# Gate products read from PSUM, ScalarE-normalised images, tanh gates and re-dealt steps in a convolution + mixture-of-experts kernel

## The chip, the cores and the metric

One Trainium2 chip, eight NeuronCores. The batch of 32 images is split, four images to a core, and no core talks to another. The metric is the device time in microseconds of the slowest core, median of several runs.

## What is computed (the reference, cut)

```python
# layer 0: fake-quantised 3x3 convolution, 64 -> 64 channels, 56x56 pixels, 32 images
ws   = max(mean(|w|), eps); qw = clip(round(w / ws), -1, 1)      # ternary weights
xs   = 127 / max(|x|) per channel over ALL images                # one maximum over the whole batch
y    = conv(round(x * xs) / xs, qw * ws) + bias
# layer 1: mixture of experts on the 56*56 pixels ("tokens") of each image
xn     = group_norm(y, 32 groups) * scale + bias
t      = tokens of xn
probs  = softmax(t @ Wg); two largest of E = 8, renormalised -> gates
ye_e   = (silu(t @ w1_e + b1_e) * (t @ w3_e + b3_e)) @ w2_e + b2_e   # 8 experts, I = 128
shared = (silu(t @ sw1 + sb1) * (t @ sw3 + sb3)) @ sw2 + sb2
out    = y + sum_e gates_e * ye_e + shared
```

## The kernel before

Each core first reads all 32 images once for the maximum of each channel (L771, L816; until some 93 us TensorE has nearly nothing to do). Then its four images follow one another.

An image lies as 128 partitions x 1568: 64 channels times two interleaved row parities, in `TILES = 4` tiles of `TN = 392` columns. The two parities are two token sets, `toka` and `tokb`. The mixture of an image is `STEPS = 36` **steps**: step k = 0 to 3 is the shared expert on tile k, the other 32 are tile by tile the eight routed experts (`tile_of`, `expert_of`). One step is:

- TensorE, `up_g` and `up_u` (the helper `up`, L1255): eight matmuls with tokens split in a high and a low part (weights `mw`), into two of three PSUM slots in rotation. `up_g(k)` waits for `h_done` of step k-2 and `up_u(k)` for `s_done` of step k-1, because they reuse those slots.
- ScalarE, `silu` (L697), PSUM to `s`; VectorE, `hidden` (L1025), `h = (u + b) * s` from PSUM.
- TensorE, `down` (L1294), `h` times `w2` into one of two PSUM banks `ye[k % 2]`; a bank is free when ScalarE has copied step k-2 out of it.
- ScalarE, `expert_out` (L709), PSUM to a ring `ye_sb` of 12 buffers, with the bias.
- `mix`: on VectorE (L1038 for the shared expert, L1049 for a routed one) or as `gate` on GpSimd (L542), the product with the token's gate `gb`; then `add` on GpSimd (L553) into `acc`.

Every engine's program is written out by hand, in the order of the steps, and each engine works strictly in that order; tables of step numbers (`AT_...` for images 1 to 3, `FIRST_...` for image 0) say after which step each piece of preparation of the NEXT image stands. `downs(p, k)` says which downs follow the ups of step k: from step 14 of image 0 on they are batched, two after every odd step (`BATCH_FROM`). `mix_at` puts VectorE's product of step k behind `hidden(k + 4)` (`LAG`), later in image 0, whose gates come late.

The preparation of image n during image n-1: convolution of image n+1 at the end of image n-1's steps (`conv`, L1120, 48 matmuls); `evac` (ScalarE, L614); statistics, mean, variance (L895 to L911; 1/sqrt by GpSimd's `std`, L520); `apply` (VectorE, L929) normalises into `xn`; `t_high` (ScalarE, L623) rounds `xn` into `tok`, `t_low` (VectorE, L939) writes the remainder into the other half; `route` and `logits` on TensorE; `top2` (twelve small VectorE instructions, L958 to L980); the exponential of the logit difference on GpSimd (`exp`, L526, four pieces); `gates` (eight small VectorE instructions, L987 to L1001); `gate_rows` transposes them on TensorE (L1210); ScalarE copies the rows to `gT`; SyncE stores `gT` to DRAM and loads it back broadcast over the partitions (`store_gates`, `load_gates`, L446, L452) into `gb`, a tile at a time. Image 0's own normalisation, tokens and gates stand at the head of its steps.

Two habits of this code matter below. The helper `top` sets a wait of VectorE for its own last instruction right behind that instruction, so that whatever stands next, related or not, waits too. And at an image's end TensorE runs `conv` tile 0, `down(34)`, `gate_rows` of the next image, `conv` tile 1, `down(35)`, `conv` tiles 2 and 3; before the last image there is no convolution left to stand between these.

```python
def top(n, j, ins):
    ins.then_inc(top_link, 1)
    dve.wait_ge(top_link, TOP_LINKS * n + j + 1)
...
conv(p + 2, [0]); down(p, STEPS - 2, STEPS); gate_rows(n)
conv(p + 2, [1]); down(p, STEPS - 1, STEPS + 1); conv(p + 2, [2, 3])
```

## Time and profile before

| what | value |
|---|---|
| median of 3 runs | 512.67 us (512.29 to 514.17) |
| the profiled execution's own time | 512.1 us |
| its span on the slowest core (core 4) | 510.6 us (cores 505.6 to 510.6) |
| TensorE busy over the span | 78% |
| VectorE | 70% |
| ScalarE | 50% |
| GpSimd | 44% |
| granted TensorE clock, mean | 0.988 on core 4 |

The span and the time around it (1.5 us) make the execution's time; the shares are means over stages with different limits, so the stages have to be looked at one by one. "Idle before" in a row is the time its engine stood still, and the name after the arrow is what ended it. The stages of core 4: maximum and weights to 93 us, first convolutions to 113.8, image 0 to 219.7, a convolution to 231.1, image 1 to 318.2, the last convolution to 329.6, image 2 to 416.2, image 3 from 420.3 to 503.9, and the tail.

### The profile page before, as it was taken

What the parts mean: (1) busy time and instruction counts of PE and PEld (TensorE: products, weight loads), DVE (VectorE), ACT (ScalarE), POOL (GpSimd) and SP (SyncE); (2) the same over time, 40 slices, a digit from 0 to 9 for tenths busy, and PEclk for the clock granted to TensorE, in tenths of its full rate; (3) what the DMA queues carried; (4) which work ended last, traced back from release to release, by engine and by line L of the source; (5) the groups of instructions that cost most, each with busy time, mean ns of one, the idle gap of its engine ahead of it and who ended that gap; (6) DMA issues with size and microseconds to landing.
All of it is one profiled execution on the core that took longest, in us unless ns stands there. A gap on an engine that the chain in (4) does not pass through costs nothing.

```text
span 510.6 us, 8271 instructions; the slowest of 8 cores (505.6 to 510.6 us)
## 1 busy us (share of the span) xinstructions
PE 399.2 (78%) x2102; PEld 291.7 (57%) x2102; DVE 356.6 (70%) x476; ACT 257.2 (50%) x360; POOL 226.5 (44%) x213
## 2 busy tenths in 40 slices
PE   0000003997999987899999999999999989999994
PEld 0000003995667554678767675876767647777662
DVE  2668968656687688875896878269867785555655
ACT  0010000554585554636786665367766655666663
POOL 6000000040140369682277587703955964276564
PEclk9999999997999999999999999999999999999999
DMA  7899899330003817619205350480062308306410
GB/s 216 286 337 320 284 294 322 129 104 1 1 1 88 174 47 160 142 41 234 83 3 126 84 140 0 112 182 1 1 143 79 65 24 198 72 1 143 124 37 16
DMA packets 12844, 61.46 MB, mean 120 GB/s; under 512 B 2816, under 2 KB 5504, under 8 KB 10624
## 3 DMA queue, kind: packets, MB, share of 16 engines
q1 hardware_dynamic: 10992, 59.01, 42.7%
q10 hardware_dynamic: 1808, 1.93, 1.3%
q8 instruction: 19, 0.31, 0.3%
q14 instruction: 25, 0.20, 0.2%
HBM read 54.91 MB, written 3.61 MB: 115 GB/s over the span
## 4 chain that ended last, share of the span: by engine, by line
PE 50%; DVE 16%; DMA 15%; issue 10%; ACT 4%; POOL 3%; DVEq 1%; SPq 1%; POOLq 0%; ACTq 0%
PE slot L1255 28%; PE ye L1294 14%; DMA amring<-in_x 12%; PE slot L1120 6%; DVE h L1025 4%; DVE amall L771 3%; ACT s L697 2%; DMA amring<-gates_d 2%; POOL acc L553 2%; DVE prod L1049 2%; POOL ew L526 1%; DVE mstage L1025 1%; PE ye L1189 1%; DVE tokb L939 1%; DVE st L895 0%
## 5 line engine op out<-in xcount | busy, mean ns | idle before, releaser
L1255 PE MATMUL slot<-toka,mw 128*128 128x392 f32 x576 | 208.9, 363 | 16.6 <-DVE h L1025 9.4
L1255 PE MATMUL slot<-tokb,mw 128*128 128x392 f32 x576 | 197.6, 343 | 0.0
L697 ACT ACTIVATE s<-slot,b_sb 128x784 f32<-128x784 f32 x144 | 131.4, 914 | 69.5 <-PE slot L1255 68.9
L1025 DVE SCALAR_TENSOR_TENSOR h<-slot,b_sb,s 128x784 f32<-128x784 f32 x108 | 111.5, 1032 | 75.6 <-ACT s L697 65.5
L1255 PEld LDWEIGHTS slot<-toka,mw 128*128 128x128 f32 x576 | 109.2, 190 | 69.1 <-issue 65.9
L553 POOL TENSOR_TENSOR acc<-acc,prod 128x392 f32<-128x392 f32 x80 | 85.3, 1066 | 117.9 <-DVE prod L1049 114.4
L1255 PEld LDWEIGHTS slot<-tokb,mw 128*128 128x128 f32 x576 | 109.8, 191 | 0.0
L1294 PE MATMUL ye<-h,w_sb 128*64 128x392 f32 x432 | 88.4, 513 | 0.9 <-DVE h L1025 0.7
L709 ACT ACTIVATE yes<-ye,b_sb 128x392 f32<-128x392 f32 x108 | 63.2, 587 | 39.0 <-PE ye L1294 35.3
L771 DVE TENSOR_REDUCE amall<-amring 128x1 f32<-128x1568 f32 x28 | 49.5, 1784 | 18.5 <-DMA amring<-in_x 18.0
L553 POOL TENSOR_TENSOR acc<-acc,pprod 128x392 f32<-128x392 f32 x44 | 48.7, 1107 | 9.0 <-POOL pprod L542 9.0
L514 POOL TENSOR_TENSOR mw<-mstage,mw 128x256 fp32r<-128x256 f32 x9 | 6.3, 739 | 91.9 <-ACT mw L671 91.9
L1025 DVE SCALAR_TENSOR_TENSOR mstage<-slot,b_sb,s 128x784 f32<-128x784 f32 x36 | 37.2, 1032 | 13.8 <-ACT s L697 9.7
L1294 PEld LDWEIGHTS ye<-h,w_sb 128*64 128x64 f32 x432 | 24.5, 136 | 33.4 <-issue 33.4
L1049 DVE TENSOR_TENSOR prod<-yes,amring 128x392 f32<-128x392 f32 x60 | 36.2, 613 | 6.4 <-DMA amring<-gates_d 2.7
L1223 PE MATMUL ye<-half_sb 128*128 128x128 f32 x68 | 9.8, 313 | 39.1 <-DVE amall L771 38.9
L1218 PE MATMUL ye<-wsum,half_sb 128*128 128x1 f32 x2 | 0.6, 346 | 45.1 <-DVE wsum L791 45.1
L542 POOL TENSOR_TENSOR pprod<-yes,amring 128x392 f32<-128x392 f32 x32 | 35.3, 1103 | 0.0
L634 ACT ACTIVATE q_own<-qtmp,magic_sb 128x784 fp32r<-128x784 f32 x6 | 5.6, 949 | 55.0 <-DVE qtmp L847 55.0
L1223 PEld LDWEIGHTS ye<-half_sb 128*128 128x128 f32 x68 | 9.5, 227 | 39.4 <-issue 39.4
L709 ACT ACTIVATE mstage<-ye,b_sb 128x392 f32<-128x392 f32 x36 | 21.1, 587 | 20.1 <-PE ye L1294 18.5
L1294 PE MATMUL ye<-mstage,w_sb 128*64 128x392 f32 x144 | 30.6, 503 | 0.8 <-ACT gT L591 0.8
(112 smaller groups left out, 355.9 us busy)
## 6 DMA issues: line engine op xcount, KB each, us to landing
amring<-gates_d SPq DMA_DIRECT2D x32, 784.0 KB, 9.8
amring<-in_x SPq DMA_DIRECT2D x29, 784.0 KB, 8.0
out<-acc SPq DMA_DIRECT2D x16, 196.0 KB, 2.1
xin<-in_x SPq DMA_DIRECT2D x3, 784.0 KB, 7.6
q_oth<-q_own SPq DMA_DIRECT2D x6, 391.5 KB, 5.3
amring<-in_x SPq DMA_DIRECT2D x3, 392.0 KB, 5.7
...
```

The lines of the kernel that those rows point to most:

```text
L514: pool.tensor_tensor(mw[:, e, :, 1, :], mstage[:, e], mw[:, e, :, 0, :].bitcast(F32), ALU.subtract).then_inc(mw_low, 1)
L542: pool.tensor_tensor(pprod[:], ye_sb[k % YE_RING][:], gb[t % 2][:, e - 1, :], ALU.mult).then_inc(mixed_p, 1)
L553: pool.tensor_tensor(acc[t][:], acc[t][:], product(p, k)[:], ALU.add).then_inc(acc_done, 1)
L697: act.activation(s_sb[k % 2][:], g_slot(k)[:, :, 0:TN], ACT.Silu, bias=b13_sb[:, expert_of(k), 0:1]).then_inc(s_done, 1)
L709: act.activation(ye_sb[k % YE_RING][:], ye[k % 2][:, 0:TN], ACT.Identity, bias=b2_sb[:, expert_of(k):expert_of(k) + 1]).then_inc(ye_read, 1)
L771: dve.tensor_reduce(amall[:, 0, i * AM_RING + j + 1:i * AM_RING + j + 2], amring[:, j, :], AX.X, ALU.max, apply_absolute_value=True).then_ ...
L1025: dve.scalar_tensor_tensor(h_sb[k % H_RING][:], u_slot(k)[:, :, 0:TN], b13_sb[:, expert_of(k), 1:2], s_sb[k % 2][:], ALU.add, ALU.mult).th ...
L1049: dve.tensor_tensor(product(p, k)[:], ye_sb[k % YE_RING][:], gb[t % 2][:, e - 1, :], ALU.mult).then_inc(mixed_v, 1)
L1120: ins = pe.matmul(conv_out[t], cw[:, k, hl, dx].rearrange("p a c -> p (a c)"), (q_own, q_oth)[k][n % 2][:, t * TR:(t + 1) * TR, dx:dx + W] ...
L1223: pe.matmul(ye[0][:, 0:P], half_sb[:], half_sb[:], start=True, stop=True)
L1255: ins = pe.matmul(out[:, a, 0:TN], mw[:, expert_of(k), w, part, :], tok[par][a][:, tokens(k)], start=start, stop=not start)
L1294: ins = pe.matmul(ye[k % 2][a * C:(a + 1) * C, 0:TN], w2_sb[:, expert_of(k), :], h_sb[k % H_RING][:, a, :], start=True, stop=True)
```

## The change

1. **Products straight from PSUM.** In images 1 to 3 every step that is VectorE's (20 of 36: the four shared and the even routed ones) has its product formed by `mix_direct` from the bank `ye`, bias and gate in one instruction, right behind the step that issues its down. `expert_out`, before for all 36 steps, remains for the 16 that are GpSimd's (GpSimd had 14). The bank of such a step is free when VectorE's product is done (`wait_bank`).
2. **Normalising.** `affine` computes a scale and a shift once; ScalarE writes the tokens' high part from the convolution's output itself, and in images 2 and 3 also `xn` (`xn_all`), so `apply` on VectorE stays for images 0 and 1 alone. `t_low` becomes a plain subtraction.
3. **Tanh gates.** `tanh` on ScalarE of half the logit difference takes the place of GpSimd's four powers; the two gates are (1 -+ tanh)/2. `gates` has seven instructions instead of eight.
4. **Waits moved.** `after` sets VectorE's wait for itself ahead of the instruction that needs the result, not behind the one that makes it.
5. **Interleaved tokens.** In image 0 the tokens of tiles 2 and 3 are made between the first steps, and image 1's statistics move from ahead of the first `hidden` to steps 3 and 4.
6. **Carried downs.** The last two downs of images 0 to 2 are issued after step 1 of the next image, and its `gate_rows` after step 0; the four convolution tiles run in one piece. VectorE's last mixes of image 0 are carried too.
7. The step tables are set anew; in image 0 GpSimd takes eight products instead of four.

```diff
-AT_AGGR, AT_MEAN, AT_DEV, AT_VAR, AT_RSTD, AT_APPLY = 1, 4, 5, 6, 6, (7, 9)
-AT_HIGH, AT_LOW = (8, 10, 12, 14), (9, 11, 13, 15)
-AT_QUANT, AT_ROUND, AT_ROUTE, AT_LOGITS = (17, 21), (18, 22), 16, 18
-AT_TOP, AT_EXP = (19, 19, 19, 21, 21, 22, 23, 23, 24, 25, 25, 26), 25
-AT_GATES = 30, 31, 31, 31, 32, 33, 33, 33
+AT_STATS, AT_AGGR, AT_MEAN, AT_DEV, AT_VAR, AT_RSTD, AT_AFFINE, AT_APPLY = (0, 1, 1, 2), 3, 4, 5, 6, 6, 8, (10, 12)
+AT_HIGH, AT_LOW = (10, 12, 14, 14), (13, 13, 15, 17)
+AT_QUANT, AT_ROUND, AT_ROUTE, AT_LOGITS = (19, 19), (20, 22), 18, 20
+AT_TOP, AT_TANH = (21, 21, 21, 23, 23, 23, 25, 25, 25, 27, 27, 27), 26
+AT_GATES = 29, 29, 29, 31, 31, 31, 33
-FIRST_ROUTE, FIRST_LOGITS = 2, 3
-FIRST_TOP, FIRST_GATES, FIRST_GT = (3, 3, 4, 4, 5, 5, 6, 6, 7, 7, 8, 8), (9, 9, 10, 10, 10, 11, 11, 11), 13
+FIRST_ROUTE, FIRST_LOGITS = 3, 4
+FIRST_TOP, FIRST_TANH, FIRST_GATES, FIRST_GT = (5, 5, 5, 6, 6, 6, 7, 7, 8, 8, 8, 9), 8, (9, 9, 10, 10, 10, 11, 11), 12
...
+    if k < TILES:
+        return FIRST_SHARED + k
+    return min(max(k + LAG, FIRST_MIX + (k - TILES) * 11 // 16), STEPS + 2)
...
+    if k % 2 == 0:
+        return []
+    return [(p, m) if m >= 0 else (p - 1, m + STEPS) for m in (k - 3, k - 2)]
...
+    return k in POOL_STEPS and not in_tail(p, k) and (p > 0 or expert_of(k) % 4 == 0)
+def direct(p, k):
+    return p > 0 and not on_pool(p, k)
...
+        def wait_bank(engine, kk):
+            p, k = divmod(kk, STEPS)
+            if direct(p, k):
+                engine.wait_ge(mixed_v, mix_count(p, k))
+            else:
+                engine.wait_ge(ye_read, evict_count(p, k))
...
+                act.activation(tok[par][a][half, part], x1[par][half, part], ACT.Identity,
+                               scale=gain[half, 0:1], bias=shift_sb[half, 0:1]).then_inc(th_done, 1)
+            def xn_all(n, par, j):
...
+                act.activation(xn[:, part], x1[par][:, part], ACT.Identity,
+                               scale=gain[:, 0:1], bias=shift_sb[:, 0:1]).then_inc(xn_done, 1)
+            def tanh(n):
+                act.wait_ge(dl_done, n + 1)
+                act.activation(ew[:], dl[:], ACT.Tanh, scale=0.5).then_inc(ew_done, 1)
...
-                    act.wait_ge(mixed_v, sum(q < p for q, _ in V_MIXES))
+                    act.wait_ge(mixed_v, mix_count(p - 1, TILES - 1))
                     for t in range(TILES):
                         evac(n, npar, t)
...
+            def after(n, j):
+                if n or j:
+                    dve.wait_ge(top_link, TOP_LINKS * n + j)
...
-                    top(n, 1, dve.tensor_tensor(eq[:], lg[:], over_e(m1), ALU.is_equal))
+                    after(n, 1)
+                    dve.tensor_tensor(eq[:], lg[:], over_e(m1), ALU.is_equal).then_inc(top_link, 1)
...
+            def mix_direct(p, par, k):
+                kk, t, e = STEPS * p + k, tile_of(k), expert_of(k)
+                dve.wait_ge(y_done, kk + 1)
...
+                    dve.wait_ge(gb_in[t % 2], 64 * p + 32 * (t // 2 + 1))
...
+                    dve.scalar_tensor_tensor(product(p, k)[:], ye[k % 2][:, 0:TN], b2_sb[:, e:e + 1],
+                                             gb[t % 2][:, e - 1, :], ALU.add, ALU.mult).then_inc(mixed_v, 1)
...
-                    pe.wait_ge(ye_read, kk - 1)
+                    wait_bank(pe, kk - 2)
...
+                    if k == (0 if p else FIRST_GT):
+                        gate_rows(p)
...
                 if ahead:
-                    conv(p + 2, [0])
-                down(p, STEPS - 2, STEPS)
-                if prep:
-                    gate_rows(n)
-                if ahead:
-                    conv(p + 2, [1])
-                down(p, STEPS - 1, STEPS + 1)
-                if ahead:
-                    conv(p + 2, [2, 3])
+                    conv(p + 2, range(TILES))
+                if not prep:
+                    for m in (STEPS - 2, STEPS - 1):
+                        down(p, m, (p, STEPS))
```

How this moves instructions, at the three places of which the prediction speaks. (In these rows `st` is the statistics, `tok` the tokens, `h` and `mstage` the buffers of the hidden layer.) VectorE at the first steps of image 0, before:

```order
L939 SCALAR_TENSOR_TENSOR toka<-xn,gnb_sb,toka 64x392 [waits xn_done,th_done]
L939 SCALAR_TENSOR_TENSOR tokb<-xn,gnb_sb,tokb 64x392 [waits xn_done,th_done]
L895 BN_STATS st<-x_1 128x6 [waits conv_read] x3
L1025 SCALAR_TENSOR_TENSOR h<-slot,b_sb,s 128x784 [waits u_done,s_done]
L895 BN_STATS st<-x_1 128x6 [waits conv_read]
L1025 SCALAR_TENSOR_TENSOR h<-slot,b_sb,s 128x784 [waits st_done,u_done,s_done]
```

and in the changed kernel:

```order
L985 TENSOR_TENSOR toka<-xn,toka 64x392 [waits xn_done,th_done]
L985 TENSOR_TENSOR tokb<-xn,tokb 64x392 [waits xn_done,th_done]
L1089 SCALAR_TENSOR_TENSOR h<-slot,b_sb,s 128x784 [waits u_done,s_done]
L985 TENSOR_TENSOR toka<-xn,toka 64x392 [waits xn_done,th_done]
L985 TENSOR_TENSOR tokb<-xn,tokb 64x392 [waits xn_done,th_done]
L1089 SCALAR_TENSOR_TENSOR h<-slot,b_sb,s 128x784 [waits u_done,s_done]
```

The first hidden now stands behind the tokens of two tiles instead of those of four and three statistics.

VectorE in image 0, steps 19 to 22, where the search for image 1's two largest logits (`lg`, `m`, `eq`, `mx`) begins, before:

```order
L1025 SCALAR_TENSOR_TENSOR mstage<-slot,b_sb,s 128x784 [waits u_done,s_done,y_done]
L958 TENSOR_REDUCE m<-lg 98x32 [waits aux_read]
L960 TENSOR_TENSOR eq<-lg,m 98x256 [waits top_link]
L1049 TENSOR_TENSOR prod<-yes,amring 128x392 [waits top_link,gb_in0,acc_done,ye_read]
L962 TENSOR_TENSOR eq<-eq,rev_sb 98x256
L1025 SCALAR_TENSOR_TENSOR h<-slot,b_sb,s 128x784 [waits top_link,u_done,s_done,y_done]
```

and in the changed kernel:

```order
L1089 SCALAR_TENSOR_TENSOR h<-slot,b_sb,s 128x784 [waits u_done,s_done,y_done]
L1004 TENSOR_REDUCE m<-lg 98x32 [waits aux_read,top_link]
L1007 TENSOR_TENSOR eq<-lg,m 98x256 [waits top_link]
L1113 TENSOR_TENSOR prod<-mstage,amring 128x392 [waits gb_in0,acc_done,ye_read]
L1010 TENSOR_TENSOR eq<-eq,rev_sb 98x256 [waits top_link]
L1089 SCALAR_TENSOR_TENSOR h<-slot,b_sb,s 128x784 [waits u_done,s_done,y_done]
```

The wait `top_link` has left the product and the hidden and stands at the small instructions alone.

TensorE between image 2 and image 3 (`toka_0`: image 2's tokens, `toka_1`: image 3's), before:

```order
L1255 MATMUL slot2<-toka_0,mw 128x392 [waits s_done]
...
L1294 MATMUL ye_1<-h_1,w2_sb 64x392 [waits h_done,aux_read,ye_read]
...
L1294 MATMUL ye_0<-h_2,w2_sb 64x392 [waits h_done,aux_read,ye_read]
...
L1210 MATMUL ye_1<-ident_r,gt_hi 64x98 [waits aux_read,ye_read,gates_done]
...
L1294 MATMUL ye_1<-mstage,w2_sb 64x392 [waits h_done,aux_read,ye_read]
...
L1255 MATMUL slot0<-toka_1,mw 128x392 [waits h_done]
```

and in the changed kernel:

```order
L1389 MATMUL ye_1<-h_1,w2_sb 64x392 [waits h_done,aux_read,ye_read]
...
L1350 MATMUL slot0<-toka_1,mw 128x392 [waits h_done]
...
L1305 MATMUL ye_1<-ident_r,gt_hi 64x98 [waits aux_read,ye_read,gates_done]
...
L1350 MATMUL slot2<-toka_1,mw 128x392 [waits h_done]
...
L1389 MATMUL ye_0<-h_2,w2_sb 64x392 [waits h_done,aux_read,mixed_v]
...
L1389 MATMUL ye_1<-mstage,w2_sb 64x392 [waits h_done,aux_read,ye_read]
```

The two downs that wait for the last hiddens, and the gate rows, now stand behind ups of image 3.

## Rows read from the trace of the kernel before

**Rows 1.** Stretches, core 4: busy us (count) of PE, PEld, DVE, ACT, POOL; clock; DMA
```profile
113.80:127.00 13.20, 9.90 (x38) 7.22 (x37) 8.89 (x15) 6.72 (x10) 0.00 (x0) 0.74 0.00 1
127.00:164.64 37.64, 36.24 (x193) 25.03 (x193) 28.44 (x47) 25.24 (x36) 7.09 (x5) 1.00 0.09 25
164.64:219.69 55.05, 46.57 (x241) 31.41 (x240) 43.33 (x63) 30.26 (x42) 34.61 (x30) 1.00 0.56 126
231.14:318.19 87.05, 84.32 (x446) 60.08 (x445) 68.71 (x89) 58.64 (x81) 50.74 (x45) 1.00 0.40 94
329.61:416.20 86.59, 84.34 (x445) 60.22 (x444) 64.47 (x85) 57.38 (x79) 48.17 (x43) 1.00 0.33 76
416.20:420.27 4.07, 2.73 (x16) 0.99 (x16) 3.57 (x5) 1.58 (x3) 3.04 (x3) 0.88 0.07 16
420.27:503.90 83.63, 83.33 (x434) 59.22 (x432) 47.18 (x58) 53.92 (x72) 46.39 (x46) 0.99 0.38 90
503.90:510.60 6.70, 0.00 (x0) 0.00 (x0) 3.31 (x7) 0.66 (x2) 1.09 (x1) 0.81 0.08 30
```
**Rows 2.** The chain of waits in image 3: start us, us, what
```profile
483.94 3.07 PE slot L1255 x16
487.01 1.47 PE ye L1294 x8
488.48 3.06 PE slot L1255 x16
```
**Rows 3.** Timeline, first steps of image 0: start us, us, instructions [idle before <-releaser]
```profile
117.42 1.72 ACT L697 ACTIVATE s<-slot,b_sb 128x784 f32<-128x784 f32 x2
119.65 1.02 DVE L1025 SCALAR_TENSOR_TENSOR h<-slot,b_sb,s 128x784 f32<-128x784 f32 x1
120.82 0.67 PE L1255 MATMUL slot<-toka,mw 128*128 128x392 f32 x1 [1.09 <-DVE h L1025]
```
**Rows 4.** Stretch within the first steps, columns as in Rows 1
```profile
118.96:125.78 6.82, 5.73 (x17) 3.58 (x16) 4.42 (x7) 1.50 (x3) 0.00 (x0) 0.50 0.00 0
```
**Rows 5.** Who waited for whom, 171.2 to 219.7: us in total, times, longest
```profile
PE slot L1255 <- DVE h L1025: 5.8, 8, 1.4
PE slot L1255 <- DVE mstage L1025: 2.6, 3, 2.1
DVE prod L1049 <- DMA amring<-gates_d: 2.7, 1, 2.7
```
**Rows 6.** Timeline, VectorE in images 0 and 1
```profile
191.54 0.42 DVE L974 TENSOR_TENSOR eq<-lg,m 98x256 f32<-98x256 f32 x1
192.27 1.03 DVE L1025 SCALAR_TENSOR_TENSOR h<-slot,b_sb,s 128x784 f32<-128x784 f32 x1 [0.31 <-DVE eq L974]
...
282.94 0.56 DVE L1049 TENSOR_TENSOR prod<-yes,amring 128x392 f32<-128x392 f32 x1
283.42 1.03 DVE L1025 SCALAR_TENSOR_TENSOR h<-slot,b_sb,s 128x784 f32<-128x784 f32 x1
```
**Rows 7.** Groups by line and form: busy us, mean ns; idle before, releasers
```profile
L1025 DVE SCALAR_TENSOR_TENSOR h<-slot,b_sb,s 128x784 f32<-128x784 f32 x108 | 111.5, 1032 | 75.6 <-ACT s L697 65.5 <-PE slot L1255 5.2 <-PE ye L1294 1.0
L1049 DVE TENSOR_TENSOR prod<-yes,amring 128x392 f32<-128x392 f32 x60 | 36.2, 613 | 6.4 <-DMA amring<-gates_d 2.7 <-ACT mstage L709 2.0 <-DVE eq L976 0.7
L939 DVE SCALAR_TENSOR_TENSOR toka<-xn,gnb_sb,toka 64x392 fp32r<-64x392 f32 x4 | 2.5, 620 | 0.9 <-ACT toka L623 0.9
```
**Rows 8.** DMA issues by line, 323 to 329: count, KB each, median us to landing
```profile
amring<-gates_d SPq DMA_DIRECT2D x2, 784.0 KB, 8.9
...
gates_d<-gT SPq DMA_DIRECT2D x1, 98.0 KB, 2.2
```
**Rows 9.** Timeline, ScalarE ahead of its first activation, the whole trace's only table load
```profile
36.17 1.28 ACT L647 ACT_TABLE_LOAD   x1 [36.17 <-DMA rev_sb<-in_rev]
```
**Rows 10.** Chain of waits in the tail: start us, us, what
```profile
502.40 1.36 POOL pprod L542
...
507.06 0.57 DVE acc L1058
```

More of the change, by code:

```diff
@@ L137, in downs @@
 def downs(p, k):
-    if batched(p, k):
-        return [m for m in (k - 3, k - 2) if m >= 0] if k % 2 else []
-    return [k - 2] if k >= 2 else []
-POOL_STEPS = [k for k in range(STEPS)
-              if k >= TILES and expert_of(k) % 2 == 0 and not AT_EXP <= k + LAG < AT_EXP + EXP_PARTS]
+    if not batched(p, k):
+        return [(p, k - 2)] if k >= 2 else []
+    if k % 2 == 0:
+        return []
+    return [(p, m) if m >= 0 else (p - 1, m + STEPS) for m in (k - 3, k - 2)]
+POOL_STEPS = [k for k in range(STEPS) if k >= TILES and expert_of(k) % 2 == 0]
 V_TAIL = 4
@@ L166, in mix_count, with evict_count @@
     return (POOL_MIXES if on_pool(p, k) else V_MIXES).index((p, k)) + 1
+EVICTED = [(p, k) for p in range(N_IMG) for k in range(STEPS) if not direct(p, k)]
+def evict_count(p, k):
+    return EVICTED.index((p, k)) + 1
 def added(p, k):
@@ L530, in _ @@
             std(1)
-            for j in range(EXP_PARTS):
-                exp(0, j)
             def gate(p, k):
@@ L704, in expert_out @@
                 act.wait_ge(y_done, kk + 1)
-                if kk >= YE_RING:
-                    before = divmod(kk - YE_RING, STEPS)
-                    act.wait_ge(mixed(*before), mix_count(*before))
+                before = [m for m in range(kk - YE_RING, -1, -YE_RING) if not direct(*divmod(m, STEPS))]
+                if before:
+                    q, m = divmod(before[0], STEPS)
+                    act.wait_ge(mixed(q, m), mix_count(q, m))
                 act.activation(ye_sb[k % YE_RING][:], ye[k % 2][:, 0:TN], ACT.Identity,
@@ L722, in body @@
                     silu(p, k)
+                    if p == 0 and k + EARLY_TOKENS < TILES:
+                        for a in range(2):
+                            t_high(0, par, k + EARLY_TOKENS, a)
                     if not batched(p, k):
-                        for m in downs(p, k):
-                            expert_out(p, m)
+                        for q, m in downs(p, k):
+                            if not direct(q, m):
+                                expert_out(q, m)
                     if p == 0 and k == FIRST_ROUTE:
@@ L739, in body @@
                         logits(n)
[L740 to L741 removed]
+                    if prep and k == AT_TANH:
+                        tanh(n)
+                    for j in range(NH):
+                        if prep and p and AT_APPLY[j] == k:
+                            xn_all(n, npar, j)
+                    for i in range(2 * NH):
+                        if prep and at_high[i] == k:
+                            t_high(n, npar, i // 2, i % 2)
                     if ahead and k in AT_ROUND:
@@ L1008, in _ @@
             deviation(0)
-            apply(0, 0, 0, first=True)
+            affine(0)
+            apply(0, 0, 0)
+            for a in range(2):
+                t_low(0, 0, 0, a)
             for t in range(1, TILES):
-                apply(0, 0, t, first=True)
+                apply(0, 0, t)
+            for t in range(1, EARLY_TOKENS):
                 for a in range(2):
-                    t_low(0, 0, t - 1, a)
-            for a in range(2):
-                t_low(0, 0, TILES - 1, a)
+                    t_low(0, 0, t, a)
             def hidden(p, k):
@@ L1302, in body @@
                     up_u(p, k, par, prep)
-                    for m in downs(p, k):
-                        down(p, m, k)
+                    for q, m in downs(p, k):
+                        down(q, m, (p, k))
                     if p == 0 and k == FIRST_ROUTE:
```

247 lines of the change are left out of this document (135 added, 112 removed).

## The prediction

> **What bounds the kernel now.** I read the stretches first [rows 1], then the chain of waits in the last image [rows 2], then the timeline where TensorE stands still, and the waits last. In image 3 the chain shows the pace that TensorE alone allows: 16 up matmuls (two steps) in 3.07 us, 8 down matmuls in 1.47, the next pair 4.54 us after the one before: 2.27 us a step, 1.54 of it up and 0.73 down [rows 2]. Image 3 runs at it: TensorE is busy 83.33 of 83.63 us. Against that the other stretches are read [rows 1]. Image 1 leaves TensorE idle 87.05 - 84.32 = 2.7 us, image 2 86.59 - 84.34 = 2.3, the passage between images 2 and 3 1.3 of 4.07. In image 0 the first three steps take 13.2 us with 3.3 idle and the clock at 0.74, steps 3 to 16 37.64 with 1.4 idle, and steps 17 to 35 55.05 where 19 steps of 2.27 would be 43.1; 8.5 of the 11.9 over are idle. There VectorE is busy 43.33 us, and nearly all that TensorE waits for is VectorE's hidden (5.8 + 2.6 us in 11 waits) [rows 5]. So TensorE bounds images 1 to 3, VectorE the second half of image 0. ScalarE, whose evictions the change takes away, is busy 58.64 of 87.05 us in image 1 and bounds nothing: an eviction less is worth nothing by itself. What can be won is some 15 us of waiting in image 0, a few between images, and the tail.
>
> **First steps of image 0: -3.5 us.** Before, silu(0) starts at 117.42, hidden(0) only at 119.65, because eight token remainders of 0.62 us and three statistics stand ahead of it on VectorE; step 2's ups wait for it until 120.82 [rows 3, 7]. The change puts four remainders (two tiles) and the statistics behind, and four of ScalarE's roundings behind silu(0): 4 x 0.62 + 3 x some 0.5 (an estimate: the statistics have as many columns as a remainder) = 4 us less ahead of hidden(0), against a one-column `affine`; it should start at some 116, and TensorE's first three steps then follow the tokens of tiles 2 and 3, each 1.2 us of VectorE between two hiddens. While it waited there, TensorE's clock fell: 6.82 us at 0.50, the lower of its two levels (1.2 instead of 2.4 GHz), which cost up to 3.4 us [rows 4]. If the shorter pause keeps the clock up, both are won, some 5 us; if it falls all the same, some 2.2. I take 3.5; ends 1 and 6.
>
> **Steps 3 to 16: -0.5 us.** The statistics come into these steps, but VectorE is busy only 28.44 of 37.64 us; the gates of image 0 are wanted a step earlier. 1.4 us idle is all there is; ends +1 and -1.4. The route of image 1 moves from step 16 to 18, into the next stretch, and costs TensorE the same there.
>
> **Steps 17 to 35 of image 0: -7 us.** VectorE's queue is the path. Of its 55.05 us: 43.33 busy, 2.7 waiting for the broadcast gates of image 0 [rows 5], and the rest behind its own waits and others. What goes: the products within these steps, 23 before and 21 now, 2 x 0.6 = 1.2 us; the denominator and reciprocal, some 0.5; the GpSimd powers, beside which small VectorE instructions are stretched, perhaps 1. The self-waits: where `top` is followed by a hidden, the hidden starts 0.31 us after the small instruction ended, and 0.08 before its end where no such wait stands (282.94 + 0.56 against 283.42) [rows 6], so 0.39 each; ten such places in these steps make 3.9 us, two thirds of which the moved waits should return (three small ones in a row still wait for each other): 2.6. The gates come as late against their use as before, since both move: I leave 2 of the 2.7. That is 1.2 + 0.5 + 1 + 2.6 + 0.7 = 6, and as fewer late hiddens also keep ScalarE's next silu in time, 7; ends 3 and 10 (the idle 8.5 and what the gaps cost in restarts). Four more products for GpSimd in image 0 are 4 x 1.4 by the one at 502.40 [rows 10], on an engine busy 34.61 of 55.05, and cost nothing.
>
> The Trainium skill speaks against the self-wait part (VectorE: DVE Perf Modes, Rules for kernel authors): chained instructions drain in any case, one should save instructions, not semaphores. By it the 2.6 us would not come, and the sum would be 496.5. The trace does not agree: the pair without a wait overlaps by 0.08 us, the pair with one is 0.31 us apart.
>
> **Images 1 and 2: -1.4 and -1.1 us**, half of what TensorE stands idle there; ends 0 and the whole 2.7 and 2.3 (and a loss, among the rivals). A direct product has no row of its own: it reads PSUM as the hidden does, with half its columns. Bounds: the 0.61 us of the product it replaces and the 1.03 of the hidden [rows 7]; I take 0.62, the two-input form of 392 columns at L939. 20 of them are 12.4 us, what VectorE's 22 products cost before (13.5). VectorE is busy 68.71 of 87.05 us, 3.8 per pair of steps against TensorE's 4.54. `xn` leaves it in image 2's and 3's preparation. ScalarE gains two passes over `xn` and a tanh and loses 20 evictions: covered by its 28 us of idleness.
>
> **Convolution stretches: 0.** TensorE does the same work; the downs and gate rows go behind ups of the next image.
>
> **Between images 2 and 3: -3.2 us.** Before, the down of step 34 waits for its hidden, the gate rows for it, the last down for ScalarE's copy, and image 3's first up for all: 4.07 us for 1.47 of downs and the short gate rows; some 2 are waiting. Moreover the clock fell: 0.88 over the passage and 0.99 over image 3 [rows 1] are 0.12 x 4.07 + 0.01 x 83.63 = 1.3 us. The ups of image 3 now stand in that place and need nothing late. Ends 1.5 and 3.7.
>
> **Tail: -1.5 us** of 6.7. GpSimd's product of step 31 starts at 502.40 and VectorE's last addition at 507.06 [rows 10]: a chain that ends because mixes run four steps behind. Directly drained steps are added two steps earlier and skip the copy. Ends 0 and 3.
>
> **A cost that is hidden: the gate rows come later.** Gate rows stood ahead of the last downs and two tiles of convolution; behind step 0, their first use (VectorE's product of step 4, behind hidden(7)) is 16 us of TensorE's work (seven ups, three pairs of downs: 7 x 1.54 + 3 x 1.47 = 15.2, and small ones) and a hidden away, 17 or so. The copy takes 1 us, the store lands 2.2 us after its issue, the broadcast 8.9 after its own [rows 8]: 13 with the issues. That leaves a cover of 4 us; in between, GpSimd and SyncE only finish and store the last tile.
>
> **The sum:** 3.5 + 0.5 + 7 + 1.4 + 1.1 + 3.2 + 1.5 = 18.2. From the profiled execution's 512.1 us (span 510.6 and 1.5 around it; 0.6 under the median of 512.67): **493.9 us**.
>
> **Rivals.** (A) *VectorE still bounds image 0*: moved self-waits return nothing, direct or not, and half of the 7 us fails, with 1 us of the images: 493.9 + 4.5 = 498.4. For it: image 0's products remain evicted ones, only two fewer. Against: the 0.39 us pairs. 0.15. (B) *Gates land late in images 1 to 3*: the cover of 4 us is gone if the last tile's store, the second broadcast pair and the image load crowd the queues. VectorE then stands before its first direct product with hiddens queued behind; 2 us an image, 500. 0.08. (C) *Tanh swaps ScalarE's table*: the trace has one table load of 1.28 us, ahead of everything [rows 9]; tanh is new. If it needed another table, four tanhs would cost eight loads, 10.3 us of ScalarE; about half would show in late silus: 499. The Trainium skill warns of that (ScalarE: Activation LUTs, What ACT_TABLE_LOAD costs): each switch of sets costs about 2.66 us, so 21 us here by its figure and 504 with half showing; the one load in this trace took 1.28. 0.05. (D) *Slower: the PSUM bank now waits for VectorE.* TensorE's next down into a bank needs the direct product done, and that stands in VectorE's queue behind a hidden and small instructions, in the same queue as the next hidden. It decides once VectorE's work for a pair of steps passes 4.54 us; 3.8 now. If images 1 and 2 then run like the second half of image 0 (55.05 / 19 = 2.9 us a step, 36 steps 104.3 each), they lose 17.3 + 17.7 = 35, and only the 15.7 us of the other parts are won: 531. 0.05. (E) *No change*: the order was not what held TensorE; other waits end at the same times, and the clock falls elsewhere. 512. 0.06.
>
> **Chances and range.** The forecast, within some 6 us of 493.9, 0.61; A 0.15, B 0.08, C 0.05, all four faster: 0.89. Same, within 0.5% (2.6 us, about what a measurement of this kernel can tell from no change): 0.05. Slower: 0.06. The best end, with the clock up and most of image 0's idleness gone, is 9 us under the forecast, 485; the upper end takes in A, B and C: 503.
>
> **What would show it.** In the changed profile: hidden(0) at some 116 us and no stretch at 0.50 behind it; steps 17 to 35 of image 0 in some 48 us (route apart) with few waits of TensorE for hidden; direct products of 0.62 us, also while GpSimd works; ups of image 3 following those of image 2 without a gap; one table load. I am wrong if the direct products wait for `gates_d`, or TensorE's downs for VectorE's products, or if image 0's second half still takes over 52 us.

## The result, and the profile after the change

The changed kernel takes **498.23 us** (median of 4 runs, 497.67 to 499.33), the kernel before 512.7: ratio 0.9715, 95% interval 0.9689 to 0.9742. That is 14.5 us less, where 18.2 were forecast: 4.3 us above the 493.9, inside the range. Now and then an execution of any of these kernels runs slower as a whole, at a lower clock of one die or both; the times and ratios below are of the others. The profiled execution after has a span of 496.4 us on its slowest core, core 1 (510.6 on core 4 before). The cores now lie between 490.4 and 496.4.

Stretches of the changed kernel, core 1 (columns as in Rows 1): steps 0 to 3 of image 0, steps 4 to 16, steps 17 to 35, image 1, image 2, image 3, the tail, and last the 6.82 us that ran at half clock before.

```profile
114.39:125.63 11.24, 9.63 (x50) 7.31 (x50) 7.99 (x12) 8.52 (x13) 0.00 (x0) 1.00 0.01 2
125.63:160.10 34.47, 32.85 (x173) 21.75 (x173) 26.18 (x48) 24.12 (x35) 0.55 (x1) 1.00 0.17 38
160.10:209.64 49.54, 46.52 (x249) 33.05 (x249) 45.72 (x62) 31.69 (x45) 36.95 (x31) 1.00 0.60 135
218.57:310.00 91.43, 87.29 (x462) 62.45 (x461) 64.11 (x91) 52.01 (x67) 51.51 (x48) 0.98 0.42 99
318.95:406.48 87.53, 85.59 (x462) 61.08 (x461) 62.31 (x87) 49.82 (x64) 48.88 (x46) 1.00 0.37 85
406.48:491.51 85.03, 84.21 (x450) 59.19 (x448) 50.08 (x62) 42.89 (x53) 48.71 (x48) 1.00 0.39 87
491.51:496.40 4.89, 0.00 (x0) 0.00 (x0) 2.20 (x4) 0.00 (x0) 0.00 (x0) 1.00 0.11 41
118.96:125.78 6.82, 6.53 (x33) 4.83 (x34) 5.21 (x8) 4.03 (x6) 0.00 (x0) 1.00 0.01 2
```

The table sets the slowest core against the slowest core. Work that moved over a border since [rows 1] has to be put back: one step is 2.27 us [rows 2], a route 1.5, two carried downs and the gate rows 2.0.

| part | before | after, like for like | difference | forecast |
|---|---|---|---|---|
| first up starts | 113.80 | 114.39 | +0.6 | 0 |
| first steps, with route | 13.20 + 2.27 | 11.24 | -4.2 | -3.5 |
| steps to 16 of image 0 | 37.64 - 2.27 - 1.5 | 34.47 | +0.6 | -0.5 |
| steps 17 to 35 | 55.05 | 49.54 - 1.5 | -7.0 | -7 |
| two convolution stretches | 11.45 + 11.42 - 2 x 2.0 | 8.93 + 8.95 | -1.0 | 0 |
| image 1 | 87.05 | 91.43 - 2.0 | **+2.4** | -1.4 |
| image 2 | 86.59 | 87.53 - 2.0 | -1.1 | -1.1 |
| passage and image 3 | 4.07 + 83.63 | 85.03 | -2.7 | -3.2 |
| tail | 6.70 | 4.89 | -1.8 | -1.5 |

The differences add up to the -14.2 us of the spans. Nearly the whole miss stands in one row, image 1. From silu to silu, like for like, its steps 0 to 8 are 4.0 us longer (17.77 + 2.0 before, 23.73 now), steps 8 to 17 0.6 longer, and the steps from 17 on 2.2 shorter. The waits of that image, from silu(0) to silu(8) (us in total, times, longest), then the timeline of the place on core 1:

```profile
PE ye L1274 <- DVE acc L1123: 2.4, 1, 2.4
DVE acc L1123 <- DMA out<-acc: 2.0, 1, 2.0
PE ye L1268 <- DVE acc L1123: 0.3, 1, 0.3
```
```profile
231.22 0.34 SPq L482 DMA_DIRECT2D out<-acc  x1
...
236.54 0.63 DVE L1123 SCALAR_TENSOR_TENSOR acc<-ye,b_sb,x 128x392 f32<-128x392 f32 x1 [2.05 <-DMA out<-acc]
...
237.42 0.55 PE L1274 MATMUL ye<-dev,group_sb 128*128 128x1 f32 x2 [2.36 <-DVE acc L1123]
```

This reads as a chain. L1123 is the direct form of the **shared** product: it reads the down of step 3 from its bank and writes tile 3's running sum. That buffer still holds image 0's tile 3 until its store, issued at 231.22, has landed. VectorE stands for it, TensorE stands for VectorE, because the bank that `group_var` wants is not free, and the clock falls. Transfers issued from 220 to 240 us (KB each, median us to landing), and the stretch behind the wait:

```profile
amring<-gates_d SPq DMA_DIRECT2D x4, 784.0 KB, 9.6
xin<-in_x SPq DMA_DIRECT2D x1, 784.0 KB, 12.2
out<-acc SPq DMA_DIRECT2D x1, 196.0 KB, 5.2
```
```profile
237.40:240.80 3.40, 3.38 (x12) 2.95 (x14) 0.71 (x1) 1.18 (x2) 0.55 (x1) 0.50 1.05 236
```

The store took 5.2 us among the gate loads; the median of the page's 16 stores is 1.9. From silu(0) to silu(8) image 1 takes 23.7 us on core 1 and 20.65 on core 4, where TensorE waits 0.77: 3.1 of the 6.0 us between these two cores, 1.6 of them the longer wait and the rest the clock. The clock need not fall: on core 7 the wait is longer still, the clock stays (timeline and stretch of core 7), and the eight steps take 22.65 us.

```profile
236.82 0.35 PE L1274 MATMUL ye<-dev,group_sb 128*128 128x1 f32 x2 [2.75 <-DVE acc L1123]
```
```profile
236.80:246.00 9.20, 9.18 (x49) 6.63 (x50) 5.80 (x8) 4.37 (x7) 3.60 (x4) 1.00 0.68 170
```

In image 3 VectorE waits for the store as well, 1.4 to 3.3 us by core, but TensorE hardly does (0.73 us on core 7, under 0.6 elsewhere): no statistics of a next image need the bank there.

What the forecast looked for elsewhere: the first steps (timeline, core 1), TensorE's waits for hidden in steps 17 to 35, the direct products (ns min/median/max), and the table load:

```profile
115.49 0.92 ACT L721 ACTIVATE s<-slot,b_sb 128x784 f32<-128x784 f32 x1
...
116.78 1.03 DVE L1089 SCALAR_TENSOR_TENSOR h<-slot,b_sb,s 128x784 f32<-128x784 f32 x1 [1.55 <-ACT s L721]
...
119.25 0.42 PE L1350 MATMUL slot<-toka,mw 128*128 128x392 f32 x1 [1.61 <-DVE tokb L985]
```
```profile
PE slot L1350 <- DVE h L1089: 2.4, 4, 0.7
```
```profile
L1134 DVE SCALAR_TENSOR_TENSOR prod<-ye,b_sb,amring x50: 609/618/626, 242.0 to 492.7; 128x392 f32<-128x392 f32 x50
```
```profile
35.72 1.28 ACT L674 ACT_TABLE_LOAD   x1 [35.72 <-DMA rev_sb<-in_rev]
```

### The profile page after: what moved, and what is told of

It reads as the page before. It is cut to its first block, busy times and chain, and to the rows that moved or that the text cites. A ratio compares the mean times of both kernels' runs of the same rounds, so it can differ in the third digit from the quotient of the medians.

```text
span 496.4 us, 8070 instructions; the slowest of 8 cores (490.4 to 496.4 us)
## 1 busy us (share of the span) xinstructions
PE 392.5 (79%) x2102; PEld 290.5 (59%) x2102; DVE 337.6 (68%) x462; ACT 228.9 (46%) x306; POOL 209.1 (42%) x206
## 4 chain that ended last, share of the span: by engine, by line
PE 59%; DMA 17%; DVE 9%; issue 7%; ACT 4%; POOL 2%; SPq 1%; DVEq 0%; POOLq 0%; ACTq 0%
PE slot L1350 34%; PE ye L1389 16%; DMA amring<-in_x 13%; PE slot L1215 6%; DMA amring<-gates_d 2%; DVE amall L809 2%; DMA out<-acc 2%; ACT s L721 2%; DVE h L1089 2%; PE ye L1284 1%; POOL pprod L555 1%; POOL acc L566 1%; DVE prod L1134 1%; DVE tokb L985 1%; ACT tokb L634 1%
## 5 line engine op out<-in xcount | busy, mean ns | idle before, releaser
L566 POOL TENSOR_TENSOR acc<-acc,prod 128x392 f32<-128x392 f32 x70 | 80.0, 1142 | 129.3 <-DVE prod L1134 86.2
L566 POOL TENSOR_TENSOR acc<-acc,pprod 128x392 f32<-128x392 f32 x54 | 56.2, 1040 | 11.0 <-POOL pprod L555 11.0
L734 ACT ACTIVATE yes<-ye,b_sb 128x392 f32<-128x392 f32 x57 | 33.6, 589 | 48.4 <-PE ye L1389 47.3
L555 POOL TENSOR_TENSOR pprod<-yes,amring 128x392 f32<-128x392 f32 x35 | 36.5, 1044 | 0.0
L1134 DVE SCALAR_TENSOR_TENSOR prod<-ye,b_sb,amring 128x392 f32<-128x392 f32 x50 | 30.8, 618 | 0.5 <-issue 0.4
```

The costliest lines, as they stand in the source:

```text
L555: pool.tensor_tensor(pprod[:], ye_sb[k % YE_RING][:], gb[t % 2][:, e - 1, :], ALU.mult).then_inc(mixed_p, 1)
L566: pool.tensor_tensor(acc[t][:], acc[t][:], product(p, k)[:], ALU.add).then_inc(acc_done, 1)
L734: act.activation(ye_sb[k % YE_RING][:], ye[k % 2][:, 0:TN], ACT.Identity, bias=b2_sb[:, expert_of(k):expert_of(k) + 1]).then_inc(ye_read, 1)
L1134: dve.scalar_tensor_tensor(product(p, k)[:], ye[k % 2][:, 0:TN], b2_sb[:, e:e + 1], gb[t % 2][:, e - 1, :], ALU.add, ALU.mult).then_inc(mi ...
```

## Experiments

Each is the changed kernel with the edit shown. The last two columns are the ratio to the kernel before, run on the same chip, and that ratio times 512.7 us, which puts the runs on one scale (the changed kernel: 498.1). The intervals of the ratios are some 1 to 2 us wide to either side; where a difference is smaller than that, the stretches of all eight cores are given with it.

| kernel | us (median) | ratio (95%) | on one scale |
|---|---|---|---|
| waits back | 502.43 | 0.978 (0.9758 to 0.9802) | 501.4 |
| sum twice | 494.9 | 0.9631 (0.9611 to 0.9651) | 493.8 |
| low spread | 497.63 | 0.9685 (0.9663 to 0.9707) | 496.5 |
| tokens first | 503.75 | 0.9794 (0.9762 to 0.9825) | 502.1 |
| three moves | 490.44 | 0.9544 (0.9523 to 0.9566) | 489.3 |
| evicted | 494.79 | 0.9627 (0.9603 to 0.9651) | 493.6 |
| xn on VectorE | 496.9 | 0.9671 (0.9649 to 0.9692) | 495.8 |
| downs at end | 508.1 | 0.9902 (0.9871 to 0.9932) | 507.7 |
| downs between | 503.63 | 0.9822 (0.9776 to 0.9867) | 503.6 |
| shared evicted | 492.88 | 0.96 (0.9572 to 0.9628) | 492.2 |
| shared evicted, moves | 487.83 | 0.9499 (0.9471 to 0.9528) | **487.0** |
| fewer on pool | 499.16 | 0.9715 (0.9686 to 0.9744) | 498.1 |

**1. Waits back.** Every chained gate instruction, in the same way:

```diff
-                    after(n, 1)
                     dve.tensor_tensor(eq[:], lg[:], over_e(m1), ALU.is_equal).then_inc(top_link, 1)
+                    dve.wait_ge(top_link, TOP_LINKS * n + 2)
```


> The changed kernel (498.2 us) with one part undone: each small gate instruction of VectorE is again followed at once by its own wait. My theory (the moved waits give VectorE back 0.39 us each where a hidden follows, and VectorE is the path in steps 17 to 35 of image 0): that stretch gets some 2.6 us longer, images 1 and 2 together at most 0.5, so 500.8 to 501.3 us, with more waits of TensorE for hidden between steps 19 and 35 of image 0. Rival A (chained instructions drain in any case): 498.2 within 0.5, and the same waits for hidden.

3.3 us slower, as the theory has it. VectorE's timeline in image 0, first of the kernel with the waits back, then of the changed one:

```profile
189.29 1.25 DVE L1021 TENSOR_TENSOR eq<-lg,m 98x256 f32<-98x256 f32 x1
190.84 1.03 DVE L1083 SCALAR_TENSOR_TENSOR h<-slot,b_sb,s 128x784 f32<-128x784 f32 x1 [0.31 <-DVE eq L1021]
```
```profile
191.59 0.55 DVE L1037 TENSOR_TENSOR oh<-eq,mx 98x256 f32<-98x256 f32 x1
192.06 1.02 DVE L1089 SCALAR_TENSOR_TENSOR h<-slot,b_sb,s 128x784 f32<-128x784 f32 x1
```

With the wait the hidden starts 0.30 us after the small instruction's end, without it 0.08 before: the 0.39 of [rows 6]. From silu(17) to image 1's first silu the kernel takes 59.9 to 60.5 us by cores, the changed one 57.0 to 58.4, in the mean 2.5 more; the same stretch of image 1 is 0.8 longer, more than expected. Here TensorE once stands 1.95 us for a hidden, and on core 0 the 3.40 us from 186.74 run at 0.53 of full clock. That adds little: on core 6 TensorE stands the same 1.95 us, its clock stays at 1.00, and the stretch takes 60.2 us all the same. Rival A falls, and with it the Trainium skill's advice for this place (VectorE: DVE Perf Modes, Rules for kernel authors: minimise the count of instructions, not the semaphores).

**2. Sum twice.** A second buffer for tile 3 (over the conv weights' staging, no longer needed):

```diff
+        acc_t.append(wstage[:].rearrange("p r c o -> p (r c o)")[:, 0:TN])
+        def acc_of(p, t):
+            return acc_t[t + (t == TILES - 1) * (p % 2)]
-                    dve.wait_ge(stored[t], 16 * p)
+                    dve.wait_ge(stored[t], 16 * max(p - (t == TILES - 1), 0))
```


> The changed kernel with a second buffer for the running sum of tile 3, in turn by images, so that the shared product of an image's tile 3 no longer waits for the store of that tile of the image before. Theory (that wait, new with the change because the shared product is now made while its down still holds the bank, stands in VectorE's queue ahead of the next hidden, keeps TensorE waiting 2.4 us for the bank on the slowest core and lets its clock fall): image 1's first half gets 3 to 4 us shorter on the slowest core, 0.8 on the fastest, the spread of the cores' spans falls from 6.0 us to 3 or less, 494.5 to 495.5 us in all. Rival (the broadcast gate loads crowd the transfer queues, and their lateness is what counts): the wait moves to the first product with gates, 497.5 to 498.5 us, spread as before.

4.3 us faster. The wait for the store is gone and none for the gate loads takes its place, so the rival falls; silu(0) to silu(8) of image 1 takes 20.1 to 20.2 us on every core, and the cores' spans lie between 490.1 and 493.7. The spread fell to 3.6, not to 3; the second half of image 0 keeps two lengths by core (57.0 and 58.4), whose cause stays open. The store's wait is shown as the cause.

**3. Low spread.**

```diff
-AT_HIGH, AT_LOW = (10, 12, 14, 14), (13, 13, 15, 17)
+AT_HIGH, AT_LOW = (10, 12, 14, 14), (12, 13, 15, 17)
```


> The changed kernel with one number moved: of the two token remainders that VectorE makes in a row at step 13 of images 1 and 2, the first goes to step 12. Theory (the pair, 0.97 and 1.69 us, stands ahead of hidden(14), and TensorE waits 1.19 us for it in step 16 of each image): both waits go, 2.0 to 2.4 us less, 495.8 to 496.2. Rival (ScalarE's extra normalisation and its two roundings at steps 12 and 14 hold up silu, so the hidden is late anyway): the 1.19 us stay, 498.2 within 0.5.

The two waits of 1.19 us go: silu(8) to silu(17) falls from 21.2 to 20.0 us in both images. Some 0.5 us of each comes back at the route, whose last remainder now is what is late (timeline, core 0):

```profile
261.81 1.37 DVE L985 TENSOR_TENSOR tokb<-xn,tokb 64x784 fp32r<-64x784 f32 x1
...
263.32 0.42 PE L1284 MATMUL ye<-toka,wg_r 128*128 128x392 f32 x1 [0.71 <-DVE tokb L985]
```

The net is 1.6 us, short of the 2.0 to 2.4 expected; the stretches show 1.4 of it on every core. A number one step earlier for the last remainder follows (kernel 5).

**4. Tokens first.**

```diff
-FIRST_STATS, FIRST_AGGR, FIRST_MEAN, FIRST_DEV, FIRST_VAR, FIRST_AFFINE, FIRST_APPLY = (3, 3, 4, 4), 5, 6, 7, 8, 10, (11, 12)
+FIRST_STATS, FIRST_AGGR, FIRST_MEAN, FIRST_DEV, FIRST_VAR, FIRST_AFFINE, FIRST_APPLY = (-1, -1, -1, 0), 5, 6, 7, 8, 10, (11, 12)
-EARLY_TOKENS = 2
+EARLY_TOKENS = 4
...
```


> The changed kernel with the order of the first steps undone: all eight token remainders and three statistics of image 1 stand ahead of hidden(0) on VectorE again, and all of ScalarE's roundings ahead of silu(0); the rest as changed. Theory (the pause both delays the steps and lets TensorE's clock fall): silu of step 4 comes 4.5 to 5 us later against the start of the convolution, a stretch of 6 to 7 us at 0.50 is back, some 503 us. Rival (the clock's fall has another cause and does not come back): 2.5 us later, 500.7 us. Rival (that time is won back later in image 0, where VectorE is the path and statistics are done by then): 498.2 within 0.8.

4.0 us slower, near the theory: from the first convolution's start to silu(4) the cores take 34.9 to 36.2 us, the changed kernel's 31.1. Two pauses are back, and the clock falls behind them (core 1: timeline, then the stretch):

```profile
120.25 0.41 PE L1356 MATMUL slot<-toka,mw 128*128 128x392 f32 x1 [2.55 <-ACT s L724]
...
122.44 0.41 PE L1356 MATMUL slot<-toka,mw 128*128 128x392 f32 x1 [1.25 <-DVE h L1092]
```
```profile
122.90:126.30 3.40, 3.40 (x11) 1.85 (x9) 1.84 (x2) 0.91 (x1) 0.00 (x0) 0.50 0.00 0
```

On cores 0 and 1 it is 3.40 us at 0.50, half of the 6.82 expected [rows 4]; on the other six the mean clock over 115 to 132 us is 0.80, which is 6.8 us at 0.50, as before the change. So of core 1's 4 us at most 1.7 is the clock, and the rest the pause.

**5. Three moves.** Kernel 2, and:

```diff
-AT_HIGH, AT_LOW = (10, 12, 14, 14), (13, 13, 15, 17)
+AT_HIGH, AT_LOW = (10, 12, 14, 14), (12, 13, 15, 16)
-FIRST_HIGH, FIRST_LOW = (11, 11, 12, 12), (12, 13, 14, 15)
+FIRST_HIGH, FIRST_LOW = (11, 12, 13, 14), (12, 13, 14, 15)
```


> The changed kernel with the second buffer for tile 3's sum, with the token remainders of images 1 and 2 at steps 12, 13, 15, 16, and with ScalarE's four roundings of image 1 in image 0 one to a step (11 to 14) in place of two and two. Theory (three separate waits of TensorE: the store, hidden(14), and silu(12) behind four roundings of 1.04 us): the second buffer 3.5 to 4.3 us, 1.9 to 2.4 for the remainders as neither hidden(14) nor the route waits any more, 0.8 to 1.0 for silu(12), so 490.5 to 492 us in all. Rival (VectorE bounds the second half of image 0, so that what steps 4 to 16 give back is lost behind): the same less the last term, 491.5 to 493.

8.8 us faster than the changed kernel, 1.2 us beyond the expected range. Each wait answers to its own edit: silu(8) to silu(17) is 20.0 us in images 1 and 2, and silu(4) to silu(17) of image 0 falls from 34.5 to 32.75, more than the 1.03 us that TensorE stood for silu(12). What image 0 gives back there is kept: its second half takes 57.1 to 58.5 us.

**6. Evicted.**

```diff
 def direct(p, k):
-    return p > 0 and not on_pool(p, k)
+    return in_tail(p, k)
 def mix_at(p, k):
+    if p:
+        return STEPS * p + k + LAG
```


> The changed kernel without the direct products of images 1 to 3 (the last four steps excepted): ScalarE evicts every step again and VectorE multiplies the evicted copy four steps later; all else as changed. Theory (an eviction less is worth nothing by itself, since ScalarE is not what bounds; and the direct shared product is what brings the new wait for the store): image 1's first half gets shorter by the store's wait, the rest stays, 494.5 to 496 us. Rival (ScalarE, with two more passes for the normalised image and 46 evictions more, delays silu, and TensorE waits for hidden in images 1 and 2): 500 to 504 us.

Without direct products, but for the last four steps of image 3 (`in_tail`), the kernel is 4.5 us *faster* than with them, and level with kernel 2, which has them all but not the wait for the store (493.6 and 493.8). So 58 evictions less (the expectation's 46 leave out the shared ones) are worth nothing outside the tail. In the tail they are: from the last silu's start to the issue of the last store it is 8.9 us here and 7.3 in the changed kernel (8.7 before), and as the last four products are direct in both, the 1.6 belongs to the products ahead of them. Image 1's silu(0) to silu(8) takes 19.1, its steps 17 to 35 with the convolution 56.1 instead of 55.4, which may be ScalarE's load; silu(8) to silu(17) is 20.6 instead of 21.2.

**7. xn on VectorE.**

```diff
-                        if prep and p and AT_APPLY[j] == k:
-                            xn_all(n, npar, j)
-                        if p == 0 and FIRST_APPLY[j] == k:
+                        if prep and (AT_APPLY if p else FIRST_APPLY)[j] == k:
                             apply(n, npar, j)
```


> The changed kernel with the normalised image of images 2 and 3 made by VectorE again, at the same steps (10 and 12). Theory (VectorE has idle time in images 1 and 2, but these passes stand ahead of hidden(11) and hidden(13), in the stretch where TensorE already waits 1.19 us for hidden(14)): steps 8 to 16 get 0.3 to 1 us longer in each image, 499 to 500 us. Rival (ScalarE's passes are what delays that stretch): 0.5 to 1 us shorter in each, 496.5 to 497.5 us.

My theory fell: 2.3 us faster, of which the stretches show 1.7 on every core. silu(8) to silu(17) is 20.25 us instead of 21.2, and TensorE's wait there 0.57 on core 0 instead of 1.19. In the changed kernel ScalarE's second pass over `xn` (1.03 us) and a rounding stand ahead of silu(13), which starts 2.93 us after silu(12), here 2.01. Hidden(13) waits 1.90 us for it, and VectorE's two remainders behind that hidden run into hidden(14). The part of the change that moves xn to ScalarE cost time as it was placed. Kernel 5 removes the same wait with a number, so the two should not add; no run has both.

**8. Downs at end.** ScalarE's evictions and VectorE's direct product of these steps move with them.

```diff
-    return [(p, m) if m >= 0 else (p - 1, m + STEPS) for m in (k - 3, k - 2)]
+    return [(p, m) for m in (k - 3, k - 2) if m >= 0]
...
                 if ahead:
                     conv(p + 2, range(TILES))
-                if not prep:
-                    for m in (STEPS - 2, STEPS - 1):
-                        down(p, m, (p, STEPS))
+                for m in (STEPS - 2, STEPS - 1):
+                    down(p, m, (p, STEPS))
```


> The changed kernel with the downs of steps 34 and 35 of each image at that image's end again (behind the convolution where there is one), the gate rows still behind step 0 of the next image. Theory: between images 2 and 3 TensorE waits for hidden(34) and hidden(35) again, 1.5 to 2 us of the 3.0 won there; where a convolution stands in between, nothing is lost; and as tile 3's last sum is then ready two steps earlier, its store lands before the shared product needs the buffer, so the slowest cores win 2 to 3.5 us in image 1: 496 to 498 us in all. Rival (the store's time does not hang on the carried downs): 499.7 to 500.5 us.

Missed by 10 us. One cause shows in TensorE's waits: behind the convolution the first ups now wait for ScalarE's evacuation of it, which stands behind the two late evictions.

```profile
PE slot L1351 <- ACT x L625: 3.7, 2, 1.9
```

**9. Downs between.** As kernel 8, with the downs between the tiles of the convolution:

```diff
+                for m in (STEPS - 2, STEPS - 1):
+                    if ahead:
+                        conv(p + 2, [m - STEPS + 2])
+                    down(p, m, (p, STEPS))
+                if ahead:
+                    conv(p + 2, [2, 3])
```


> As the kernel with the downs of steps 34 and 35 at their image's end, but with these downs between the tiles of the convolution, as before the change, so that ScalarE's evictions of them no longer hold up its evacuation of the convolution. Theory (what made that kernel 10 us slower was ScalarE's queue: two evictions that wait for late downs, ahead of the evacuation for which the next image's first ups wait; the carried downs themselves are worth 1.1 us between images 2 and 3): the stretches from step 17 of images 0 and 1 to the next image's first silu give back 2 us each, and tile 3's store comes earlier, 496 to 499 us. Rival (the carried downs are worth that much, whatever the queue): 505 to 508 us.

Between the two: that queue accounts for some 4 us, and 5.5 over the changed kernel remain. Net of the 1.47 us of moved downs, the ends of images 0 and 1 are 0.6 longer on most cores, the passage to image 3 is 1.1 longer (49.15 against 46.6), as expected. The beginnings of the images are relieved of those 1.47 us and yet only some 0.5 shorter on most cores. The store is not earlier, because tile 3's last sums wait for VectorE's products, not for the downs (core 0):

```profile
227.96 1.03 POOL L566 TENSOR_TENSOR acc<-acc,prod 128x392 f32<-128x392 f32 x1 [0.86 <-DVE prod L1112]
...
231.27 0.34 SPq L482 DMA_DIRECT2D out<-acc  x1
...
236.65 0.63 DVE L1122 SCALAR_TENSOR_TENSOR acc<-ye,b_sb,x 128x392 f32<-128x392 f32 x1 [2.11 <-DMA out<-acc]
```

The shared products, in turn, come two downs sooner, so the wait now appears in image 2 on every core (silu(0) to silu(8) there 22.4 us on core 0), where the changed kernel has it on core 2 alone. How much of the 5.5 us is the carry alone was not separated from it.

**10. Shared evicted.**

```diff
 def direct(p, k):
-    return p > 0 and not on_pool(p, k)
+    return p > 0 and k >= TILES and not on_pool(p, k)
```

The shared products are placed as the evicted ones of kernel 6.

> The changed kernel with the shared products of images 1 to 3 (12 of the 62 direct instructions) evicted by ScalarE and added four steps later again; the products with gates stay direct. Theory (only the direct shared sums wait for the store and hold TensorE's bank meanwhile): steps 0 to 7 of image 1 take 19.1 us on all cores instead of 20.7 to 23.7, those of image 2 18.8 instead of 19.7 to 21.1, the tail stays at 7.3, so 492 to 493.5 us. Rival (the gated direct products delay hidden there as well): steps 0 to 7 stay above 20 us in both, 494.5 to 496.

5.9 us faster, as expected: silu(0) to silu(8) is 19.1 us in images 1 and 2 on all eight cores, and the tail stays at 7.3. Twelve instructions out of 62 carried the loss. That is 1.6 us more than kernel 2 gave. There, with the store's wait gone, silu(0) to silu(8) still takes 20.1 and 19.6 us, and the two matmuls of the statistics wait 0.33 and 0.21 us in image 1 (core 7) for the direct sums to leave the bank; here neither waits.

**11. Shared evicted, moves.** Kernel 10 with the two table lines of kernel 5.

> The kernel with evicted shared products and, besides, the token remainders of images 1 and 2 at steps 12, 13, 15, 16 and ScalarE's roundings of image 1 one to a step. Theory (the waits are separate): 1.6 us less in each of images 1 and 2, 1 to 1.8 in image 0, so 487.5 to 489.5 us. Rival (with the shared evictions on ScalarE again, silu comes late in steps 8 to 17): 490 to 491 us.

The best version, 0.5 us under the expected range, 5.0% under the kernel before and 11 us under the changed one; its cores lie between 484.1 and 486.3. TensorE's waits over 0.6 us in the whole program, those of the load stage left out:

```profile
PE slot L1351 <- DVE tokb L986: 1.6, 1, 1.6
PE slot L1216 <- DVE h L1090: 1.5, 1, 1.5
PE slot L1351 <- DVE h L1090: 1.2, 3, 0.6
PE ye L1390 <- DVE prod L1135: 0.7, 1, 0.7
```

**12. Fewer on pool.**

```diff
-    return k in POOL_STEPS and not in_tail(p, k) and (p > 0 or expert_of(k) % 4 == 0)
+    return k in POOL_STEPS and not in_tail(p, k) and (p > 0 or expert_of(k) == E)
```


> The changed kernel with four gated products of image 0 (those of expert 4) taken from GpSimd and given to VectorE again. Theory (VectorE is the path in the second half of image 0): that stretch gets 1.2 to 2.4 us longer, 499.4 to 500.6 us. Rival (after the change VectorE has room there): 498.2 within 0.6.

My theory fell: no difference, and image 0's second half takes 56.9 to 57.9 us. VectorE's groups from silu(17) to silu(35) of image 0 (busy us, mean ns | idle before) show why, first the changed kernel, then this one:

```profile
L1113 DVE TENSOR_TENSOR prod<-yes,amring 128x392 f32<-128x392 f32 x15 | 10.0, 684 | 1.7 <-DMA amring<-gates_d 1.7
...
L1051 DVE TENSOR_TENSOR gt<-oh,p 98x256 f32<-98x256 f32 x1 | 1.2, 1245 | 0.0
L1060 DVE CAST gt_hi<-gt 98x256 fp32r<-98x256 f32 x1 | 1.1, 1114 | 0.0
```
```profile
L1113 DVE TENSOR_TENSOR prod<-yes,amring 128x392 f32<-128x392 f32 x17 | 10.6, 642 | 1.8 <-DMA amring<-gates_d 1.8
...
L1051 DVE TENSOR_TENSOR gt<-oh,p 98x256 f32<-98x256 f32 x1 | 0.4, 418 | 0.0
L1060 DVE CAST gt_hi<-gt 98x256 fp32r<-98x256 f32 x1 | 0.3, 280 | 0.0
```

VectorE makes more products, 1.2 us with those of the other form, and gets as much back (busy 41.22 us in all against 41.91): two small instructions take 0.42 and 0.28 us instead of 1.25 and 1.11, beside a GpSimd that works less (30.76 us busy against 34.64). L1060 is long on all eight cores of the changed kernel and on one here, L1051 on three and on one. So VectorE's load did not grow, and whether it still bounds this stretch is not shown. The Trainium skill has a rule that fits (SBUF — State Buffer, section SBUF: two separate sides): VectorE and GpSimd share one pair of ports, locked for a whole instruction, and the other engine waits. The trace of the changed kernel agrees for the two-input L1051: where it takes 1.25 us (core 1), it ends 0.28 after GpSimd's addition beside it; where it takes 0.42 (core 0), that addition lasts 1.78 us instead of 1.43.

## Why the prediction was off by 4 us

- **Images 1 and 2** is the step that failed. "Half of what TensorE stands idle there" gave -1.4 and -1.1; image 1 measured +2.4. The step priced the direct product right (0.62 forecast, 0.618 measured, 609 to 626 ns while GpSimd works) and took it for the old product at another address. It is also the old product four steps *earlier*, and for the shared experts its target is a buffer with a store pending. Kernel 2 shows the wait for that store as the cause of 4.3 us, and kernel 10 adds 1.6 for the bank that the direct shared sums still hold. The gain itself came, in the steps from 17 on (2.2 us in image 1). Image 2 met its -1.1, but as a balance: it too lost 1.19 us at hidden(14) (kernel 3).
- **"ScalarE ... covered by its 28 us of idleness"** failed as well. A stage's idle time does not cover a pass that stands just ahead of what the next hidden needs (kernels 3 and 7).
- **Steps 3 to 16** were forecast at -0.5 and came out at +0.6. Four roundings in two steps hold silu(12), and kernel 5 gets 1.8 us by spreading them.
- **First steps**: -4.2 instead of -3.5. The step was right, and the taken value stood between two cases of which the better came true: hidden(0) at 116.78 and clock 1.00 where 0.50 had been. Kernel 4 undoes both for 4.0 us.
- **Steps 17 to 35**: -7.0 as forecast, in 48.0 us without the route, and TensorE's waits for hidden fell to 2.4 us [rows 5]. Of its pieces the self-waits are borne out (2.6 taken; kernel 1 loses 2.5 in this stretch). The 1.2 us for products is not: kernel 12 gives more of them back at no cost. How the other 4.5 us divide among tanh, the gates' order and the shorter waits for their transfer stays open.
- **Passage and image 3** -2.7 for -3.2, **tail** -1.8 for -1.5: sizes. Kernel 6 puts the share of the tail that direct products ahead of the last four have at 1.6. **Convolution stretches** were put at 0 and gave 1.0, a figure that hangs on the 2.0 us put back.
- **The hidden cost** held: no direct product waited for `gates_d`, the cover of 4 us was there. But "GpSimd and SyncE only finish and store the last tile" is where the store was seen and passed over; the gate loads took their time out of it.
- **Rivals**: A is refuted by kernel 1, C by the single table load. That the measured time lies nearer to A's 498.4 than to the forecast is chance: its mechanism is not what cost the 4 us. B had the right crowd, the last tile's store among the gate loads, and the wrong victim. D had the right link, TensorE held by VectorE's read of a bank, but as a matter of throughput; it came as one late operand, at 0.8 to 2.75 us by core and not 35.
